# Decoder layer on one core: column groups for the first softmax's product, the first norm on ScalarE, and the router's weights in fewer passes

## What was changed

Three parts. (1) From batch 2 on, the six matmuls of the first softmax's product go to two places of one bank, partitions 0 to 15 and 32 to 47, three to each, in turns; ScalarE copies the second group to SBUF, VectorE adds it to the first while it takes the maximum, and the exponential reads the sum from SBUF. Batches 0 and 1 stay as they were. (2) From batch 2 on, the first norm is made by ScalarE as x * rstd + shift, four operations of 128 x 256; GpSimd makes the shift in two small operations. (3) In the router, the eight small comparisons with multiplication become two comparisons over 128 x 64 (`choose`, ahead of the wait for ScalarE's exponentials) and two multiplications over 128 x 64; the addition stays.

```diff
 
 
 WARM = 48
+Z_SECOND = 32
 X_H = 256.0
 X_W = 64.0
 X_Z = 4096.0
...
         x_bo = sb("x_bo", [P, C, E])
         h1p = sb("h1p", [P, 2, K2, C, P], F16)
         h1T = sb("h1T", [P, 2, K2, S], F16)
+        z_all = sb("z_all", [H, S])
+        z_top = sb("z_top", [H, 1])
         z_nmax = sb("z_nmax", [H, 1])
         z_bias = sb("z_bias", [H, 1])
         z_exp = sb("z_exp", [H, S])
...
         rstd = [sb(f"rstd{n}", [P, C]) for n in range(3)]
         minus_mean = sb("minus_mean", [P, C])
         shift = sb("shift", [P, C])
+        minus_mean_x = sb("minus_mean_x", [P, C])
+        shift_x = sb("shift_x", [P, C])
 
 
         loads = [
...
         h_ready = [sig(f"h_ready{n}", 1 if n == 1 else 2, 1) for n in range(3)]
         mean_turned = sig("mean_turned", 1)
         shift_made = sig("shift_made", 1)
+        mean_x_turned = sig("mean_x_turned", 1, -3)
+        shift_x_made = sig("shift_x_made", 1, -3)
         h2_normed = sig("h2_normed", 1)
 
         half_x = [sem(f"half_x_{name}") for name in ("loaded", "stats", "aggr", "eps", "rstd")]
...
         h1T_moved = sig("h1T_moved", 16)
         h2T_hi = sig("h2T_hi", 2)
         h3T_hi = sig("h3T_hi", 2)
+        z_moved = sig("z_moved", 1, -2)
         z_maxed = sig("z_maxed", 2)
         z_exped = sig("z_exped", 1)
         z_summed = sig("z_summed", 1)
...
         top_found = sig("top_found", 1)
         shifted = sig("shifted", 2)
         l_exped = sig("l_exped", 2)
-        weighed = sig("weighed", 8)
+        weighed = sig("weighed", 11)
         comb_stored = sig("comb_stored", 16)
         comb_loaded = [sig(f"comb_loaded{n}", 32) for n in range(2)]
         tanh_done = sig("tanh_done", MID)
...
 
             eng.wait_ge(signal.sem, value)
             eng.sem_inc(held[eng.engine], 1)
+
+        def one_group(b):
+
+            return isinstance(b, int) and b < 2
 
         def backwards(row):
 
...
                 pool.wait_ge(rstd_done[1].sem, rstd_done[1].at(b, 1))
                 pool.tensor_tensor(shift[:, 2:C], minus_mean[:, 2:C], rstd[1][:, 2:C], ALU.mult).then_inc(shift_made.sem, 1)
 
+            def make_shift_x(b):
+
+                pool.tensor_scalar(minus_mean_x[:], mean_var[0][:, :, 0], -1.0, None, ALU.mult).then_inc(mean_x_turned.sem, 1)
+                pool.wait_ge(mean_x_turned.sem, mean_x_turned.at(b, 1))
+                pool.wait_ge(rstd_done[0].sem, rstd_done[0].at(b, 1))
+                pool.tensor_tensor(shift_x[:], minus_mean_x[:], rstd[0][:], ALU.mult).then_inc(shift_x_made.sem, 1)
+
             def part_mid(b, j, late=False):
 
                 pool.wait_ge(mid_hi.sem, mid_hi.at(b, j + 1))
...
 
                     if n and j == (4 if d else 5 if m else 1):
                         reciprocal_deviation(it + 1, 0)
+                        if d:
+                            make_shift_x(it + 1)
                     if m and j == (7 if first else 5):
                         reciprocal_deviation(it - 1, 2)
                     if m and j == (8 if first else 6):
...
                     act.wait_ge(h1T_moved.sem, h1T_moved.at(b - 4, 16))
                 act.activation(h1p[:, 0].rearrange("p k c e -> p c k e"), x_in[:].rearrange("p c (k e) -> p c k e", k=K2),
                                ACT.Copy).then_inc(h1p_hi.sem, 1)
+
+            def normalise_x(b):
+
+                act.wait_ge(shift_x_made.sem, shift_x_made.at(b, 1))
+                for c in range(C):
+                    last = act.activation(x_in[:, c], x_in[:, c], ACT.Identity, bias=shift_x[:, c:c + 1],
+                                          scale=rstd[0][:, c:c + 1])
+                    if c % 2:
+                        last.then_inc(h_ready[0].sem, 1)
 
             def normalise_last(b, it):
 
...
                 act.wait_ge(y_stored.sem, y_stored.at(b, 0))
                 act.activation(x_out[:], x_res[:], ACT.Copy).then_inc(x_kept.sem, 1)
 
+            def move_z(b):
+
+                act.wait_ge(score.ready.sem, score.is_ready(b, "z"))
+                act.wait_ge(z_split.sem, z_split.at(b - 1, 1))
+                act.activation(z_exp[:], score.bank("z")[Z_SECOND:Z_SECOND + H, :], ACT.Copy).then_inc(z_moved.sem, 1)
+
             def z_powers(b):
                 act.wait_ge(z_maxed.sem, z_maxed.at(b, 2))
-                act.activation(z_exp[:], backwards(score.bank("z")[0:H, :]), ACT.Exp, bias=z_bias[:],
+                z_in = score.bank("z")[0:H, :] if one_group(b) else z_all[:]
+                act.activation(z_exp[:], backwards(z_in), ACT.Exp, bias=z_bias[:],
                                scale=D ** -0.5 / (X_H * X_W), accum_out=z_sum[:]).then_inc(z_exped.sem, 1)
 
             def iteration(it, f, m, d, n, c=None):
...
                 if d:
                     powers(it - 2)
                 if c == 6:
+                    move_z(it)
                     z_powers(it)
                     part_z(it)
                 for g in range(K2):
...
                         if j - 1 < C:
                             exp_scores(it, it - 1, j - 1)
                     if n and d and j == 6:
+                        normalise_x(it + 1)
                         part_h1(it + 1)
                     if first and j == AHEAD:
                         part_context_columns(4)
...
                 if d:
                     part_mid(it - 2, MID - 1)
                 if n and d:
+                    move_z(it + 1)
                     z_powers(it + 1)
                 elif n:
                     part_turned(it, it + 1, h1T, h1T_hi, "h1")
...
 
             def z_max(b):
                 score.take(dve, b, "z")
-                dve.wait_ge(score.ready.sem, score.is_ready(b, "z"))
-                dve.reduce_max(z_nmax[:], score.bank("z")[0:H, :], AX.X, negate=True).then_inc(z_maxed.sem, 1)
+                if one_group(b):
+                    dve.wait_ge(score.ready.sem, score.is_ready(b, "z"))
+                    dve.reduce_max(z_nmax[:], score.bank("z")[0:H, :], AX.X, negate=True).then_inc(z_maxed.sem, 1)
+                    dve.wait_ge(z_maxed.sem, z_maxed.at(b, 1))
+                    dve.tensor_scalar(z_bias[:], z_nmax[:], D ** -0.5 / (X_H * X_W), None,
+                                      ALU.mult).then_inc(z_maxed.sem, 1)
+                    return
+                dve.wait_ge(z_exped.sem, z_exped.at(b - 1, 1))
+                hold(dve, z_moved, z_moved.at(b, 1))
+                dve.tensor_tensor_reduce(z_all[:], score.bank("z")[0:H, :], z_exp[:], 1.0, -3e38, ALU.add, ALU.max,
+                                         z_top[:]).then_inc(z_maxed.sem, 1)
                 dve.wait_ge(z_maxed.sem, z_maxed.at(b, 1))
-                dve.tensor_scalar(z_bias[:], z_nmax[:], D ** -0.5 / (X_H * X_W), None,
+                dve.tensor_scalar(z_bias[:], z_top[:], -D ** -0.5 / (X_H * X_W), None,
                                   ALU.mult).then_inc(z_maxed.sem, 1)
 
             def part_values(it, b, c):
...
 
             def weigh(b):
 
+                choose(b)
                 dve.wait_ge(l_exped.sem, l_exped.at(b, 2))
                 dve.reduce_sum(l_sum[:], l_exp[:], AX.X).then_inc(weighed.sem, 1)
                 dve.tensor_scalar(w_one[:], e2[:], 1.0, None, ALU.add).then_inc(weighed.sem, 1)
-                dve.wait_ge(weighed.sem, weighed.at(b, 3))
+                dve.wait_ge(weighed.sem, weighed.at(b, 5))
                 dve.scalar_tensor_tensor(w_den[:], l_sum[:], 1e-9, w_one[:], ALU.mult, ALU.add).then_inc(weighed.sem, 1)
-                dve.wait_ge(weighed.sem, weighed.at(b, 4))
+                dve.wait_ge(weighed.sem, weighed.at(b, 6))
                 dve.reciprocal(w_1[:], w_den[:]).then_inc(weighed.sem, 1)
-                dve.wait_ge(weighed.sem, weighed.at(b, 5))
+                dve.wait_ge(weighed.sem, weighed.at(b, 7))
                 dve.tensor_tensor(w_2[:], w_1[:], e2[:], ALU.mult).then_inc(weighed.sem, 1)
 
+            def choose(b):
+
+                dve.wait_ge(weighed.sem, weighed.at(b, 1))
+                numbers = expert_no[:].rearrange("p (o e) -> p o e", o=1).to_broadcast([P, C, NE])
+                for n, choice in enumerate((comb1, comb2)):
+                    dve.tensor_tensor(choice[:], numbers, top_f[:, :, n:n + 1].to_broadcast([P, C, NE]),
+                                      ALU.is_equal).then_inc(weighed.sem, 1)
+
             def combine(b):
 
-                dve.wait_ge(weighed.sem, weighed.at(b, 6))
-                for c in range(C):
-                    dve.tensor_scalar(comb1[:, c], expert_no[:], top_f[:, c, 0:1], w_1[:, c:c + 1],
-                                      ALU.is_equal, ALU.mult)
-                    last = dve.tensor_scalar(comb2[:, c], expert_no[:], top_f[:, c, 1:2], w_2[:, c:c + 1],
-                                             ALU.is_equal, ALU.mult)
-                last.then_inc(weighed.sem, 1)
-                dve.wait_ge(weighed.sem, weighed.at(b, 7))
+                dve.wait_ge(weighed.sem, weighed.at(b, 8))
```

(24 more changed lines are left out.)

## What the kernel has to compute

```python
def _layernorm(x, axis=-1, eps=1e-05):
    m = jnp.mean(x, axis=axis, keepdims=True)
    v = jnp.var(x, axis=axis, keepdims=True)
    return (x - m) / jnp.sqrt(v + eps)
...
def _L0_attn_ref(x, W_A, W_V, W_O, b_O):        # B=8, S=512, E=256, H=16, D=16
    z = jnp.einsum('bse,he->bsh', x, W_A) * SCALING
    z = jax.nn.softmax(z, axis=1)               # over the 512 positions
    ...                                         # roll by position, times the values, W_O, b_O
...
def _L0_ffn_ref(x, router_w, ...):
    logits = (flat @ router_w).astype(jnp.float32)
    probs = jax.nn.softmax(logits, axis=-1)
    weights, indices = jax.lax.top_k(probs, TOP_K)                    # TOP_K = 2
    weights = weights / (weights.sum(axis=-1, keepdims=True) + 1e-09)
    comb = jnp.sum(jax.nn.one_hot(indices, N_ROUTED) * weights[..., None], axis=1)
...
x = x + _L0_attn_ref(_layernorm(x), ...)
x = x + _L0_xattn_ref(_layernorm(x), ctx_1024, ctx_1024, ...)
x = x + _L0_ffn_ref(_layernorm(x), ...)
```

## The kernel as it stood

| | before |
|---|---|
| median of 3 runs, us | 584.83 (584.59 to 585.09) |
| profiled execution, its own time, us | 583.97 |
| its span, us | 582.2 |
| TensorE matmul busy, us (share) | 552.7 (95%) |
| VectorE busy, us (share) | 436.6 (75%) |
| ScalarE busy, us (share) | 235.0 (40%) |
| GpSimd busy, us (share) | 180.7 (31%) |

### Its profile

How to read it: one execution, slowest core, us unless ns; L and a number is a source line. 1 busy time by engine, 2 the same in 40 slices (tenths; PEclk the granted TensorE clock), 3 DMA queues, 4 the chain that set the end, 5 groups by cost and what they waited for, 6 DMA issues and landing times. The chain is left out here.

```text
span 582.2 us, 13728 instructions
## 1 busy us (share of the span) xinstructions
PE 552.7 (95%) x5164; PEld 377.3 (65%) x5164; DVE 436.6 (75%) x1132; ACT 235.0 (40%) x463; POOL 180.7 (31%) x223
## 2 busy tenths in 40 slices
PE   5788899999999999999999999999999998999997
PEld 4576567566685667766686668666866675666455
DVE  5868687768886697868886888779876766677754
ACT  4565544444334333444334434333352332432332
POOL 4215250322622144222612342234321341223124
PEclk9989999999999999999999999999999999999999
DMA  8895696892439913594449742893179226300251
GB/s 257 288 367 191 220 362 180 188 352 83 109 88 254 316 51 92 117 286 150 109 99 249 233 108 72 191 318 99 48 160 321 66 73 115 72 2 1 75 109 37
DMA packets 90737, 94.75 MB, mean 163 GB/s; under 512 B 28224, under 2 KB 76224, under 8 KB 90432
## 3 DMA queue, kind: packets, MB, share of 16 engines
q1 hardware_dynamic: 90688, 94.09, 57.9%
HBM read 75.66 MB, written 12.12 MB: 151 GB/s over the span
## 5 line engine op out<-in xcount | busy, mean ns | idle before, releaser
L652 POOL TENSOR_TENSOR mid<-gated,mid 128x512 f16<-128x512 f32 x72 | 86.4, 1200 | 238.8 <-ACT mid L813 238.6
L813 ACT ACTIVATE mid<-gated 128x512 f16<-128x512 f32 x72 | 45.1, 626 | 105.0 <-DVEq L1126 99.8
L145 PE MATMUL wide<-w_d,mid 128*128 128x256 f16 x288 | 78.5, 273 | 0.0
L147 PE MATMUL wide<-w_d,mid 128*128 128x256 f16 x288 | 78.5, 273 | 0.0
L146 PE MATMUL wide<-w_d,mid 128*128 128x256 f16 x288 | 78.5, 272 | 0.0
L1104 DVE SCALAR_TENSOR_TENSOR gated<-gated,score 128x512 f32<-128x512 f32 x72 | 49.0, 681 | 36.7 <-ACT gated L808 35.6
L145 PE MATMUL score<-h3T,w_gu 128*128 128x512 f16 x160 | 60.7, 379 | 0.9 <-DVEq L125 0.8
L145 PE MATMUL rows<-h3T,w_gu 128*128 128x512 f16 x160 | 60.6, 379 | 0.0
L146 PE MATMUL rows<-h3T,w_gu 128*128 128x512 f16 x160 | 60.6, 379 | 0.0
L147 PE MATMUL rows<-h3T,w_gu 128*128 128x512 f16 x160 | 60.6, 379 | 0.0
L147 PE MATMUL score<-h3T,w_gu 128*128 128x512 f16 x160 | 60.6, 379 | 0.0
(11 more groups left out here) (225 smaller groups left out, 1370.5 us busy)
## 6 DMA issues: line engine op xcount, KB each, us to landing
toep<-z_scratch SPq DMA_DIRECT2D x14, 2048.0 KB, 17.3
stage<-comb_scratch SPq DMA_DIRECT2D x32, 512.0 KB, 8.5
toep<-z_scratch SPq DMA_DIRECT2D x4, 1024.0 KB, 11.2
x_bo<-in_x SPq DMA_DIRECT2D x8, 512.0 KB, 11.8
x_in<-in_xr SPq DMA_DIRECT2D x7, 512.0 KB, 11.7
qT<-q_scratch SPq DMA_DIRECT2D x7, 512.0 KB, 3.9
vx<-v_scratch SPq DMA_DIRECT2D x7, 512.0 KB, 5.1
out<-x_out SPq DMA_DIRECT2D x7, 512.0 KB, 3.0
```

The source lines that it names most:

```text
L145: pe.matmul(out, stationary[0], moving[0], start=start, stop=False, **kw)
L147: return pe.matmul(out, stationary[1], moving[0], start=False, stop=stop, **kw)
L652: pool.tensor_tensor(mid_slot(j, 1, late), gate_slot(j, late), mid_slot(j, 0, late), ALU.subtract).then_inc(mid_split.sem, 1)
L813: act.activation(mid_slot(j, 0, late), gate_slot(j, late), ACT.Copy).then_inc(mid_hi.sem, 1)
```

## Measured

New time over old: 0.9951, so close to no change.

The changed kernel took 581.62 us (median of 5 runs, 581.15 to 582.56), the kernel before 584.76 us in the same comparison (5 runs, 583.65 to 585.09). The ratio is 0.9951 with a 95% interval from 0.9936 to 0.9965: about 0.5% faster, 3.1 us. The forecast was 581.3 us.

A forecast was written before the change was run, and what follows sets the result against it. TensorE was taken to set the pace in steady work. Six batches' 3.3 us, less 0.3 for batch 2, plus 0.5 early and in the tail, made 3.5 us saved: 581.3 us, range 579.4 to 583.9.

The forecast's parts named there:

- TensorE sets the pace in the steady part: Steady work: TensorE busy 83.75 of 84.00 us, so only shortening its own stream there shortens the kernel.
- The product gains 0.55 us: First softmax's product: three steps of 0.216 us left instead of six, 0.65 us less a batch at best, 0.55 counted.
- an allowance: Same product: 0.55 us counted instead of 0.65, for weights of two groups loaded in between and pairs not overlapping fully.
- The softmax's chain: First softmax: the second group's extra copy and the wait for it add about 0.7 us, off TensorE's path.
- Six batches count, less 0.3 us for batch 2: Six batches give 3.3 us; 0.3 off because batch 2's product starts its iteration with a chain behind it.
- What moves between the other engines mostly does not count, but 0.5 us early and in the tail: Work moved off VectorE mostly gains nothing; 0.5 us gained early and in the tail, where TensorE waits for VectorE.
- VectorE's relief: Each iteration: VectorE gains some 2.5 us, from the norm's four operations moved away and fewer, larger router operations.
- The router: VectorE's router: eight small operations of 287 ns become four larger ones, part of its 2.5 us an iteration.
- the sum of 3.5 us: Whole kernel: 3.3 us from six batches, less 0.3, plus 0.5 early and in the tail; 581.3 us.
- The way to a slower kernel: Product stays at 0.216 us a matmul, ScalarE delays gates about 0.4 us an iteration: about 587 us; chance of slower 0.07.

## Review

### Why the prediction was right, and which of its steps were off

The main cause of the gain is that the first softmax's product takes 0.75 us of TensorE's time instead of 1.39 us, because three of its six matmuls run in another column group. With all engines doing the same instructions and only the second group moved to the same columns as the first (its sums are then wrong), the product took 1.39 us again, each of the five iterations in which it counts grew by 0.61 to 0.62 us, and the kernel took 585.00 us against 584.06 us of the kernel before in the same comparison. Five times 0.62 us is 3.1 us, as much as the whole change brought (584.76 to 581.62 us); what was gained besides, 0.6 us in the tail, and what was lost, 0.9 us in iteration 3, offset each other in part. Most of the 0.62 us depends on a second part of the change, the norm taken off VectorE: with the product alone in two groups an iteration was 0.26 us shorter.

- **TensorE sets the pace in the steady part.** This was right: it was busy 83.75 of 84.00 us before and 83.71 after, and 0.61 us less an iteration came out of 0.64 us less at the product.
- **The product gains 0.55 us: three of six steps of 0.216 us, less an allowance.** The direction was right, the size too small: it gained 0.64 us, which is the three steps, the full overlap. The allowance for weights loaded in between and for an imperfect pair was not needed. The softmax's chain, counted 0.7 us longer for the extra copy, was shorter: from the product's start to the exponential 3.03 us before and 2.70 after, at batch 7. The Trainium skill, in "TensorE: Matmul & The Clock Gate", Part 3 on row and column tiling, tells that small matmuls in distinct column groups of the array run side by side. This trace agrees: the six start in three pairs.
- **Six batches count, less 0.3 us for batch 2.** Batch 2 gave next to nothing, so 0.55 us should have come off. TensorE stands still in the middle of the product of the values with the softmax's result, until 6.5 to 6.8 us after batch 2's product for the softmax has started, be that long or short: it waits 0.50 us there in the kernel before and 1.22 us in the changed one. With batch 2 left in one group it waited 0.46 us, and the kernel took 580.91 us, a ratio of 0.9948 to before where the full change has 0.9951. What it waits for stays open.
- **What moves between the other engines mostly does not count, but 0.5 us early and in the tail.** This is the step that was wrong in kind. Alone, the relief was worth nothing in the steady part, as I said: with norm and router changed and the product in one group an iteration took 62.12 us, as before (62.09). VectorE's relief was 2.95 us of busy time an iteration, where I had counted 2.5. But with the product alone in two groups, norm and router as before, 0.26 us an iteration were saved and not 0.61. The next work of TensorE that depends on VectorE, the router's logits, then comes 0.64 us sooner, while VectorE ended the low half of their input `h3T` only 0.47 us ahead of them before (413.23 against 413.70 us). So they meet it not yet made: it ends at 412.20 us, the logits start at 412.35, and 0.33 us are lost. With the norm gone from VectorE that half ends 0.52 us ahead of the logits (411.56 against 412.08), at the same short product. The norm was no second gain but the condition for most of the first: 0.35 us of each 0.61. With the groups and this norm, but the router as before, an iteration took 61.47 us, so it was the norm and not the router. I read VectorE's 70 busy microseconds of 84 as room, and did not look at how far ahead of TensorE it was at the next point where they meet, though the trace of the kernel before has it.
- **The router.** In the steady part its five passes change nothing (61.47 us with nine, 61.48 with five). In the tail they take 0.63 us from the stretch between the last logits and the copy of the turned weights (10.19 to 9.56 us): a wait of TensorE of 0.8 us for VectorE is gone. That is about the 0.5 us that I counted for the early part and the tail together. Early, nothing was gained: the first copy of the turned weights came 0.58 us later than before, 0.50 of it from ahead of the change. With nine passes TensorE did wait 0.58 us for the router's weights in iteration 2, but the waits behind it were shorter by nearly as much. In whole runs the tail's gain doesn't show: with the nine passes put back the kernel took 581.22 us, 0.9943 of before.
- **Given back.** In iteration 3 TensorE waits 0.8 us for the second norm, which it did not before; the last section tells of it. The profiled executions of the changed kernel, of the one with the groups issued in sequence and of the one with both groups in the same columns have it, the others do not; it is worth 0.89 us (68.93 us from iteration 3 to 4 against 68.04 us in the two kernels of otherwise the same steady part that are without it). Whether the other runs of these kernels have it is not known. I had not foreseen it.

So the sum of 3.5 us came near the measured 3.1 us by errors that partly cancel: five products at 0.62 us (3.1 us) instead of six at 0.55 less 0.3 (3.0 us), the tail's 0.6 us instead of 0.5, and 0.9 us given back in iteration 3. These add up to 2.8 us, near the 2.88 us that the two traces differ by from the first copy on. That the time came within 0.4 us of the forecast is in part luck. The way to a slower kernel that I named, no overlap and a late ScalarE, did not come: ScalarE's 2.1 us of norm an iteration delayed no gate that TensorE waits for, as an iteration takes 61.48 us with them and 61.83 with the norm on VectorE.

### What to carry to other kernels

Where a matmul uses few output columns of the array and TensorE sets the pace, send half of the passes to another column group and let the engines behind it add the halves; the price was one copy of 589 ns on an engine with room. Then look at the next place where TensorE meets another engine: a busy share says little, what counts is how far ahead of the meeting that engine ends, here 0.47 us against the 0.64 us won. Here small rewrites on an engine that is off the path paid only in the tail, where it is on the path: 0.63 us by the router's fewer passes.

### What the runs showed of the hardware that I had not expected

**The order of issue did not matter for the two column groups.** With three matmuls of one group issued ahead of three of the other, the product took 0.76 us, as against 0.75 us in turns, and the kernel 581.48 us. I had expected that only neighbours overlap, which would have made about 1.2 us. The Trainium skill, in "TensorE: Matmul & The Clock Gate", Part 3, "The mechanism", states that matmuls start and end strictly in program order; by that only the third and the fourth matmul of this order could run side by side, and one step of 0.216 us less than 1.39 us gives an estimate of about 1.2 us. The measurement differs from it and decides. The trace does not tell which record belongs to which group.

**VectorE and GpSimd hold each other up.** The norm that TensorE waited for in iteration 3, VectorE's and GpSimd's timelines, first in the kernel before, then in the kernel after:

```profile
184.74 0.73 DVE L1013 TENSOR_SCALAR h<-x_res,mean_var,rstd 128x256 f32<-128x256 f32 x2 [0.44 <-POOL rstd L638]
...
185.16 1.32 POOL L652 TENSOR_TENSOR mid<-gated,mid 128x512 f16<-128x512 f32 x1
```

```profile
185.07 1.71 DVE L1053 TENSOR_SCALAR h<-x_res,mean_var,rstd 128x256 f32<-128x256 f32 x2 [0.81 <-POOL rstd L650]
...
185.16 1.16 POOL L671 TENSOR_TENSOR mid<-gated,mid 128x512 f16<-128x512 f32 x1
...
186.93 1.07 PE L1500 MATMUL turned<-ident,h 128*128 128x128 f32 x8 [0.80 <-DVE h L1053]
```

Before, VectorE's two operations started first and took 0.73 us, and GpSimd's took 1.32 us instead of 1.16. After, VectorE started 0.33 us later though its input was ready at the same time (184.6 us), GpSimd's operation had its usual 1.16 us, and VectorE's two took 1.71 us, 0.98 more. The same is seen in the tail of the changed kernel, where the sum of the router's weights takes VectorE 1.12 us instead of 0.23 beside a GpSimd operation of 1.16 us; in the kernel before one of the router's small operations there takes 1.13 us instead of 0.29. The Trainium skill, in "Trainium Architecture — The Big Picture", on what it means for kernel authors, calls the port that the two share an exclusive lock and no split of bandwidth. The trace agrees in that VectorE's 0.98 us more are nearly the whole of GpSimd's 1.16 us. That these rows are the lock at work, and that a start a third of a microsecond later turned the order round and cost TensorE 0.8 us, was not tried by itself; why VectorE started later is not shown.
